# Turning part of x with VectorE's 32 by 32 transpose, from a second load in 256 B runs

## What was changed

x of duos 3 to 6 is loaded a second time. A second load of a duo is four DMAs of 64 KB, each to 32 partitions: partition 32a + r gets, from row r of each of the eight 32-row blocks of the duo, columns 64a to 64a + 63, a run of 256 B. One VectorE instruction for a duo turns each 32 by 32 block and writes x transposed straight into the ring in SBUF that the first layer's products read. TensorE's transposes and ScalarE's copy stay for duos 0, 1, 2 and 7. The first load of x stays for all duos, as VectorE still adds it. The second load of duo j is issued right behind the first one.

```diff
+BLOCK = 32
+BLOCK_DUOS = range(3, 7)
...
+        x_blocks = sbuf("x_blocks", [P, len(BLOCK_DUOS), 2 * P // BLOCK, K * BLOCK])
...
+        def act_turn(j):
+
+            return j - sum(1 for i in BLOCK_DUOS if i < j)
...
+            def load_x_blocks(j):
+
+                rows = x_pairs[2 * j:2 * j + 2].rearrange("j (b r) d -> r (j b) d", r=BLOCK)
+                at = BLOCK_DUOS.index(j)
+                for a in range(P // BLOCK):
+                    sp.dma_start(x_blocks[a * BLOCK:(a + 1) * BLOCK, at],
+                                 rows[:, :, a * K * BLOCK:(a + 1) * K * BLOCK]
+                                 ).then_inc(x_blocks_loaded[at], 16)
...
             load_x(3)
+            load_x_blocks(3)
             for quad in range(1, 4):
                 cats = categories(quad)
                 for pair in range(4 * quad, 4 * quad + 4):
                     load_w0(pair, cats)
                     if pair % 2 and pair // 2 + 2 < DUOS:
                         load_x(pair // 2 + 2)
+                        if pair // 2 + 2 in BLOCK_DUOS:
+                            load_x_blocks(pair // 2 + 2)
...
             def copy_xT(j):
-                act.wait_ge(xT_filled, j + 1)
+                act.wait_ge(xT_filled, act_turn(j) + 1)
...
-                if j + 1 < DUOS:
+                if j + 1 < DUOS and j + 1 not in BLOCK_DUOS:
                     copy_xT(j + 1)
...
+            def transpose_x_blocks(j):
+                at = BLOCK_DUOS.index(j)
+                dve.wait_ge(x_blocks_loaded[at], 16 * (P // BLOCK))
+                dve.wait_ge(prod0_done, 2 * j - 2)
+                nc.vector.transpose(xT_ring[:, j % 2].rearrange("p k u (b r) -> p k (u b) r", r=BLOCK),
+                                    x_blocks[:, at].rearrange("p g (c k) -> p k g c", k=K)
+                                    ).then_inc(xT_by_dve, 1)
...
             copy_x1T(1)
+            transpose_x_blocks(3)
             for j in range(2, DUOS - 1):
                 add_x(2 * j)
                 add_x(2 * j + 1)
                 copy_out(2 * j - 2)
                 copy_out(2 * j - 1)
                 copy_x1T(j)
+                if j + 2 in BLOCK_DUOS:
+                    transpose_x_blocks(j + 2)
...
             def multiply_w0(pair):
                 j, u = pair // 2, pair % 2
-                pe.wait_ge(xT_ready, j + 1)
+                if j in BLOCK_DUOS:
+                    pe.wait_ge(xT_by_dve, BLOCK_DUOS.index(j) + 1)
+                else:
+                    pe.wait_ge(xT_ready, act_turn(j) + 1)
                 pe.wait_ge(w0_loaded[pair], 32)
...
             for j in range(1, DUOS - 1):
                 transpose_x1([2 * j, 2 * j + 1])
-                if j + 2 < DUOS:
+                if j + 2 < DUOS and j + 2 not in BLOCK_DUOS:
                     transpose_x(j + 2)
```

More of the change, by code:

```diff
@@ L92, in two_conditional_layers @@
         x_loaded = [sem(f"x_loaded{j}") for j in range(DUOS)]
+        x_blocks_loaded = [sem(f"x_blocks_loaded{j}") for j in BLOCK_DUOS]
         w0_loaded = [sem(f"w0_loaded{j}") for j in range(PAIRS)]
@@ L114, in two_conditional_layers @@
         xT_ready = sem("xT_ready")
+        xT_by_dve = sem("xT_by_dve")
         w1_filled = sem("w1_filled")
@@ L371, in transpose_x @@
                 if j:
-                    pe.wait_ge(xT_ready, j)
+                    pe.wait_ge(xT_ready, act_turn(j))
                 for k in range(K):
```

## What the kernel has to compute

```python
# x (32, 64, 256); itok_B_2_61 (32,) ids of 64 categories; itok_B_0_7 (32,) ids of 8 subjects
def L0(x, category_ids, weight, bias):          # weight (64, 256, 256), bias (64, 256)
    W = weight[category_ids]
    b = bias[category_ids]
    return jnp.einsum('bli,bio->blo', x, W) + b[:, None, :]

def L1(x, subject_id, weight, bias):            # weight (8, 256, 256), bias (8, 256)
    W = weight[subject_id]
    b = bias[subject_id]
    return jnp.einsum('bnh,boh->bno', x, W) + b[:, None, :]

x = x + L0(x, itok_B_2_61, L0_weight, L0_bias)
x = x + L1(x, itok_B_0_7, L1_weight, L1_bias)
```

## The kernel as it stood

| | before |
|---|---|
| time, median of 3 runs | 55.67 us (55.54 to 56.16) |
| the profiled execution's own time | 55.99 us |
| its span | 54.2 us |
| TensorE matmuls busy | 49.6 us (91%) |
| ScalarE busy | 25.9 us (48%) |
| VectorE busy | 24.5 us (45%) |
| granted TensorE clock | 1.0 in all slices |
| read from HBM, written | 12.67 MB, 2.10 MB |

### Profiler output for the unedited kernel

One profiled execution on the slowest core, in us unless ns is written; L12 is line 12 of the kernel. 1 busy time (PEld: TensorE's weight loads), 2 busy tenths in 40 slices (PEclk: granted clock), 3 DMA queues, 4 the chain that ended last, 5 costly groups with the idle time before them and its releaser, 6 DMA issues.

```text
span 54.2 us, 1197 instructions
## 1 busy us (share of the span) xinstructions
PE 49.6 (91%) x413; PEld 33.6 (62%) x413; DVE 24.5 (45%) x61; ACT 25.9 (48%) x47; POOL 1.0 (2%) x8
## 2 busy tenths in 40 slices
PE   2999978997999999999999999999999999999900
PEld 1778846575657667667665866676676656656400
DVE  2700352437815346354463833554464447646330
ACT  0731735164479973826745490856349278000000
POOL 4200000000000000000000000000000000000000
PEclk9999999999999999999999999999999999999999
DMA  0599999999999999999999999999615000400252
GB/s 0 79 363 355 369 367 397 388 387 373 371 375 377 386 369 390 362 372 388 372 382 382 371 373 387 387 382 385 227 49 193 12 0 36 158 0 0 109 181 97
DMA packets 10168, 14.84 MB, mean 274 GB/s; under 512 B 866, under 2 KB 5042, under 8 KB 10162
## 3 DMA queue, kind: packets, MB, share of 16 engines
q1 hardware_dynamic: 10064, 14.68, 76.5%
q10 hardware_dynamic: 98, 0.08, 0.6%
HBM read 12.67 MB, written 2.10 MB: 272 GB/s over the span
## 4 chain that ended last, share of the span: by engine, by line
PE 70%; DMA 14%; SPq 8%; issue 2%; DVE 1%
PE ps_prod L400 26%; PE ps_prod L431 26%; DMA w_all<-in_w 14%; PE ps_x1T L410 8%; PE ps_xT L376 7%; PE ps_prod L425 4%; SPq L138 3%; SPq L149 3%; SPq L141 1%; SPq L132 1%; DVE out_all L308 1%
## 5 line engine op out<-in xcount | busy, mean ns | idle before, releaser
L227 ACT ACTIVATE w_ring<-w_T 128x512 f32 x30 | 17.0, 622 | 7.3 <-PE ps_prod L431 6.6
L400 PE MATMUL ps_prod<-w_all,xT_ring 128*64 128x256 f32 x128 | 15.8, 386 | 0.6 <-DMA w_all<-in_w 0.6
L431 PE MATMUL ps_prod<-w_ring,x1T_ring 128*64 128x256 f32 x128 | 16.1, 378 | 0.0
L400 PEld LDWEIGHTS ps_prod<-w_all,xT_ring 128*64 128x64 f32 x128 | 8.6, 136 | 5.1 <-issue 1.2
L431 PEld LDWEIGHTS ps_prod<-w_ring,x1T_ring 128*64 128x64 f32 x128 | 8.6, 136 | 3.7
L287 DVE TENSOR_TENSOR x_ring<-ps_prod,x_all 128x256 f32<-128x256 f32 x16 | 6.8, 423 | 8.9 <-PE ps_prod L400 8.9
L308 DVE TENSOR_TENSOR out_all<-ps_prod,x_ring 128x256 f32<-128x256 f32 x16 | 6.8, 424 | 8.2 <-PE ps_prod L431 8.2
L200 ACT ACTIVATE xT_ring<-ps_xT 128x512 f32<-128x512 f32 x8 | 4.8, 596 | 6.9 <-PE ps_xT L376 6.9
L410 PE MATMUL ps_x1T<-identity,x_ring 128*128 128x128 f32 x32 | 5.4, 287 | 0.0
L300 DVE TENSOR_TENSOR x1T_ring<-ps_x1T,b_cols 128x512 f32<-128x512 f32 x7 | 4.8, 692 | 1.1 <-PE ps_x1T L410 1.1
L410 PEld LDWEIGHTS ps_x1T<-identity,x_ring 128*128 128x128 f32 x32 | 3.4, 140 | 3.1 <-issue 2.3
(11 more groups left out here) (33 smaller groups left out, 10.1 us busy)
## 6 DMA issues: line engine op xcount, KB each, us to landing
w_all<-in_w SPq DMA_DIRECT2D x32, 256.0 KB, 8.3
x_all<-in_x SPq DMA_DIRECT2D x8, 256.0 KB, 8.9
w_nat<-in_w SPq DMA_DIRECT2D x4, 512.0 KB, 6.3
out<-out_all SPq DMA_DIRECT2D x7, 256.0 KB, 5.5
out<-out_all SPq DMA_DIRECT2D x2, 128.0 KB, 1.7
tables<-in_tables ACTq DMA_DIRECT2D x1, 80.0 KB, 2.9
id_rows<-in_ids ACTq DMA_DIRECT2D x1, 0.2 KB
```

The costliest lines, as they stand in the source:

```text
L227: last = nc.scalar.activation(w1_ring[:, b % 8].rearrange("p k o -> p (k o)"), w1_T[:, bass.ds(subs[b % 8], 1)].rearrange("p a k o -> p (a ...
L400: last = nc.tensor.matmul(ps_prod0[pair % 2][half, 0:D], xT_ring[:, j % 2, k, u, half], w0_all[:, 2 * pair + h, k, :], start=(k == 0), sto ...
L431: last = nc.tensor.matmul(ps_prod1[pair % 4][half, 0:D], x1T_ring[:, j % 2, k, u, half], w1_ring[:, (2 * pair + h) % 8, k, :], start=False ...
```

## Forecast, written ahead of the run

TensorE, gapless from 13.4 to 51.6 us, was taken as the bound. Four loads take 6.4 us, 3.2 us over the spare time; less 1.9 us saved, 1.3 us slower: 57.0 us, between 53.9 and 59.3 us.

## On the chip

The kernel now needs 8.5% more time.

The changed kernel takes 60.45 us (60.28 to 60.84) against 55.74 us before: a ratio of 1.085 (95% interval 1.079 to 1.092). The forecast was slower, 57.0 us in a range up to 59.3 us; the loss is 4.7 us and not 1.3 us. The traced executions took 55.99 us before and 60.28 us after, with spans of 54.2 and 58.5 us.

What follows compares the result with a forecast made beforehand.

Steps and rivals of the forecast that it cites:

- the saving: TensorE, x transposes of four duos taken out: 4 x 0.47 = 1.9 us less work, all on the path.
- VectorE's turns: VectorE, four transposes of 128x512, near 0.69 us each: priced at nothing, as the sums behind them are needed later.
- what eats it: Queue of loads: 1 MB more ahead of pair 11's matrices; TensorE waits 3.2 us for them and saves 1.9 us.
- the price of a block load: Queue of loads: an extra load of 256 KB costs 1.6 us, about twice a full-size load; four take 6.4 us.
- a price by bytes: Extra load priced by its bytes alone: 0.74 us per 256 KB; loads would stay ahead, giving 53.8 us.
- one by packets: Extra load priced by packets at 66 ns each: 1,024 packets over 16 engines take 4.2 us.
- 3.2 us of spare time: Ahead of pair 11's matrices: 5.1 us less the 1.9 us gain leaves 3.2 us, 0.8 us per extra load.
- where the spare time is: Pair 11's matrices land near 31.6 us, wanted at 36.7 us; pair 5's land near 21 us, wanted near 22 us.

## Review

### Why the time went the forecast way and over three times as far

**The main cause.** The change loses 4.7 us because its block loads hold up the first layer's matrices in the one queue of loads: the last matrix of pair 11, behind all four of them, landed at 40.77 us in place of 31.73 us. The largest part of the loads' price comes from writing only 32 partitions with each DMA. With the same bytes, runs and number of DMAs spread over 128 partitions the kernel took 56.79 us in place of 60.45 us. From the kernel with VectorE's turns and no second load (53.98 us) the steps are: 1.0 us for the bytes, 1.5 us for runs of 256 B in place of 1 KB, 0.3 us for four DMAs in place of one (within the spread of the runs), 3.7 us for 32 partitions in place of 128. Taken in the other order, after the bytes, four DMAs to 32 partitions in runs of 1 KB cost 2.9 us, in the same order of rows, and the short runs then 2.6 us: the two make each other dearer.

**Right: the saving.** The forecast took 4 x 0.47 us = 1.9 us of TensorE's transposes off the path and priced VectorE's turns at nothing. With the turns and without the loads the kernel gained 1.75 us (53.98 against 55.73 us), and VectorE took 703 ns for a turn.

**Right: what eats it.** The forecast said that the loads decide, as 1 MB more stands in a full queue ahead of the matrices. The kernel before with these loads alone took 61.08 us. Against that the change is 0.6 us faster by the medians, and in the traces its last matrix of pair 11 landed 0.8 us earlier, so that not even this is shown to be the work of the turns: in the four turns behind the block loads TensorE waits for the matrices anyway, and work that is taken out ahead of a wait only makes the wait longer.

**Wrong: the price of a block load, 1.6 us.** This is the step that failed. The price was put between a price by bytes (0.74 us) and one by packets (4.2 us), and so took the length of the runs for the only thing that differs from other loads. By the slices of the trace, and by the landing of pair 11, a load cost 2.3 us. In runs of 256 B to all 128 partitions it cost 1.2 to 1.4 us, less than was forecast; 32 partitions add the other 0.9 to 1.1 us, and the forecast had no term for them. It counted 3.2 us of spare time ahead of pair 11 once the transposes are gone. With 2.3 us in its own sum, 4 x 2.3 - 3.2 = 6.0 us of waiting less 1.9 us saved gives 4.1 us of loss; 4.7 us were measured by the medians, and 4.3 us lie between the spans of the two traces.

The Trainium skill, page "DMA: Bandwidth & Descriptors", section "Specifications", gives 512 B as the smallest transfer for full rate. The trace agrees in direction: 256 KB to 128 partitions took 1.2 us in runs of 256 B, against the 0.7 us that the bytes take at 378 GB/s.

**Right for the change: where the spare time is.** The forecast took pair 11, after four loads, for the pair that decides, with 5.1 us of spare time in the kernel before, and left pair 5 about 1 us. In the trace of before pair 11's last matrix landed 4.9 us ahead of its products (31.73 and 36.64 us), and pair 5's 0.9 us (21.05 and 21.96 us). In the changed kernel 2.0 us (1.39 and 0.60) of the 4.7 us of waits lie ahead of pairs 4 and 5 already, but pair 11's landing sets the sum of them all. The early turn counts by itself where the loads are cheap. With a second load in runs of 1 KB to 128 partitions, TensorE waited 0.88 and 0.33 us ahead of pairs 4 and 5, and nowhere later. How much of that is the load's is open, as the kernel with no second load waited 1.0 us ahead of pair 5 in its traced execution of 54.58 us.

**What a wait costs beside its length.** A wait between two pairs breaks the stream of products: eight took 1.08 us on each side, where sixteen without a break took 1.88 us. Over four turns that is 1.1 us, and the sum of the chain needs it. A forecast that goes by when pair 11's matrices land, as this one did, does not: they come no later for it.

What stays open: how far the price of 32 partitions depends on which of the four groups comes next in the queue was not tried, nor was a single DMA with the change's own order of rows. In runs of 256 B, therefore, the 3.7 us may hold a share of that order.

### What to carry to other kernels

The price of a DMA here had at least three factors: its bytes (1.0 us), the length of its runs (1.5 to 2.6 us) and the number of partitions that it writes (2.9 to 3.7 us, the lower with four DMAs for one counted in). Before a load is added to a full queue, look for the first consumer behind it and not only for the one behind the most added bytes: here pair 5 had 0.9 us to spare and pair 11 4.9 us. And work saved on an engine that waits for loads once in each turn is not saved: without the loads the turns gained 1.75 us, with them at most 0.6 us.

### What the runs showed that had not been expected

A second load of 256 KB cost 2.3 us as four DMAs to 32 partitions each in runs of 256 B, 1.7 us in runs of 1 KB, and 1.2 us as one DMA to 128 partitions in runs of 256 B; in each the engines showed 9 tenths or more busy, so the busy share of the engines did not show the rate here. VectorE's 32 by 32 transpose of 128x512 f32 took 703 ns, hardly more than a plain pass of that shape (692 ns), though it reads with a stride of two elements.

Each trace has three transfers of 16 KB in another queue, q8 of kind "instruction"; the first starts between 18.4 and 22.6 us and takes 1.1 to 1.2 us. With no second load it started at 19.3 us, and the last matrix of pair 5 landed 2.9 us behind that of pair 4, in place of 1.4 us before the change; with one second load of 1 KB runs it started at 18.4 us, and pair 4 was the late one. That this transfer makes the matrices late was not tested.
